# Attention strips: rows interleaved by four, query strips placed by transfers instead of selection products

**Profile.** One profiled execution on the slowest core, in us unless ns is written; L12 is line 12 of the kernel. 1 busy time (PEld: TensorE's weight loads), 2 busy tenths in 40 slices (PEclk: granted clock), 3 DMA queues, 4 the chain that ended last, 5 costly groups with the idle time before them and its releaser, 6 DMA issues.

```text
span 838.0 us, 17572 instructions
## 1 busy us (share of the span) xinstructions
PE 742.5 (89%) x5374; PEld 568.0 (68%) x5374; DVE 635.1 (76%) x1875; ACT 502.4 (60%) x990; POOL 399.2 (48%) x462
## 2 busy tenths in 40 slices
PE   6589999998988797987799999789999998997997
PEld 5477888887877686876688888545555555553775
DVE  5969765576588586779867786688888888884896
ACT  2745665565754665775466776355555555555796
POOL 5456776177002777510377760356775344555000
PEclk9689999999999999999999999899999999999899
DMA  9395689773113229212125220245555454441011
GB/s 315 107 315 182 220 295 255 264 225 86 39 51 97 70 67 370 56 28 66 51 69 154 85 69 14 77 114 135 146 135 142 118 172 123 119 124 27 13 39 51
DMA packets 96497, 106.57 MB, mean 127 GB/s; under 512 B 12724, under 2 KB 70468, under 8 KB 95127
## 3 DMA queue, kind: packets, MB, share of 16 engines
q1 hardware_dynamic: 76856, 78.04, 29.3%
q0 software_dynamic: 8608, 18.22, 8.5%
q10 hardware_dynamic: 10944, 9.18, 3.9%
HBM read 69.21 MB, written 36.18 MB: 126 GB/s over the span
## 4 chain that ended last, share of the span: by engine, by line
PE 49%; DVE 20%; POOL 11%; issue 9%; DMA 5%; ACT 4%; SPq 2%; DVEq 0%; ACTq 0%; POOLq 0%
POOL yg L657 5%; PE y_ps L2067 3%; PE y_ps L1937 3%; PE y_ps L2166 3%; PE hid_ps L2052 3%; PE hid_ps L2142 2%; PE hid_ps L2143 2%; PE tr_ps L2222 2%; PE hid_ps L2154 2%; POOL xr L648 2%; PE hid_ps L1925 2%; DVE negmax L1334 2%; PE hid_ps L2036 2%; DVE hl L1280 1%; POOL rstd L789 1%
## 5 line engine op out<-in xcount | busy, mean ns | idle before, releaser
L648 POOL DMA_INDIRECT xr<-b_tokens,idx_sb x70 | 67.3, 962 | 115.9 <-DVE idx_sb L909 94.7
L1937 PE MATMUL y_ps<-region,hh 128*128 x312 | 83.6, 345 | 11.6 <-DVE hl L1147 10.9
L1334 DVE TENSOR_REDUCE negmax<-hid_ps 128x4 f32<-128x512 f32 x128 | 85.6, 684 | 6.3 <-PE hid_ps L2143 5.9
L1147 DVE TENSOR_TENSOR hl<-hid_ps,hh 128x512 fp32r<-128x512 f32 x78 | 53.8, 690 | 46.9 <-ACT hh L1577 46.0
L657 POOL DMA_INDIRECT yg<-a_rows,idx_a x64 | 61.3, 958 | 39.5 <-issue 39.5
L679 POOL DMA_INDIRECT yg<-b_rows,idx_b x64 | 61.8, 966 | 37.9 <-issue 36.1
L2143 PE MATMUL hid_ps<-region 128*128 128x512 f32 x128 | 75.7, 594 | 0.0
L2067 PE MATMUL y_ps<-region,hh 128*128 x280 | 75.5, 347 | 0.1
L1571 ACT ACTIVATE zb<-hid_ps 128x512 f32<-128x512 f32 x78 | 46.4, 595 | 43.7 <-PE hid_ps L1917 41.9
L1937 PEld LDWEIGHTS y_ps<-region,hh 128*128 128x128 f32 x312 | 59.2, 190 | 18.3 <-issue 18.2
L1939 PE MATMUL y_ps<-region,hl 128*128 x312 | 69.7, 224 | 0.0
(11 more groups left out here) (359 smaller groups left out, 2296.1 us busy)
## 6 DMA issues: line engine op xcount, KB each, us to landing
region<-k_strips SPq DMA_DIRECT2D x128, 64.0 KB
region<-k_strips SPq DMA_DIRECT2D x32, 256.0 KB, 3.0
region<-hl SPq DMA_DIRECT2D x128, 64.0 KB
k_strips<-k_halves SPq DMA_DIRECT2D x24, 256.0 KB
region<-nought SPq DMA_DIRECT2D x6, 1024.0 KB, 14.0
a_rows<-yo SPq DMA_DIRECT2D x20, 256.0 KB, 3.4
b_rows<-yo SPq DMA_DIRECT2D x18, 256.0 KB, 2.1
staged<-a_w_in SPq DMA_DIRECT2D x16, 256.0 KB, 6.0
```

What stands on the lines that cost most here:

```text
L648: g.indirect_dma_start(xr[:, q % 3, j * RB:j * RB + w], None, src, bass.IndirectOffsetOnAxis(ap=rows.bitcast(U32), axis=0)).then_inc(x_til ...
L1334: v.tensor_reduce(negmax[:, s % 2, b, :], hid_ps[b % 2][:].rearrange("p (i k) -> p i k", i=HG), AX, ALU.max, negate=True).then_inc(c_max, 1)
L1937: t.matmul(y[:, c0:c0 + 2 * P], hh[:, n % 2, cs], w2a[:, bass.ds(e * (2 * FA) + c * 2 * P, 2 * P)], start=c == 0, stop=False)
```

**Timings so far.**

| what | before |
|---|---|
| time, median of 3 runs (lowest to highest) | 1050.04 us (1045.64 to 1051.05) |
| span of the profiled execution | 838.0 us |
| time of that execution | not among the recorded figures |
| busy over the span: TensorE, VectorE, ScalarE, GpSimd | 89%, 76%, 60%, 48% |
| busy from 610 to 640 us, of 30 us: TensorE, VectorE, ScalarE | 28.62, 25.88, 17.31 us |
| granted TensorE clock in that stretch; share of the DMA engines' time | 1.00; 0.52 |
| key strips of 256 KB loaded from 600 to 720 us | 17 |
| SyncE's idle time from 600 to 720 us, all waits | 10.8 + 3.4 + 2.5 + 0.5 us |
| first scores of stage C; GpSimd's reciprocal root that VectorE waits for | 531.38 us; 537.72 to 539.39 us |
| last row store of stage B issued | 532.19 us |

**Computes.**

```
def _L1_xattn_ref(q, k, v, Wq, Wk, Wv, bv, Wo, bo):     # q: layernorm(x), k = v: ctx_1024
    qh = (q @ Wq.T).reshape(Bq, Sq, 16, 8).transpose(0, 2, 1, 3)      # 16 heads of 8
    kh = (k @ Wk.T).reshape(Bq, Sq, 16, 8).transpose(0, 2, 1, 3)
    vh = (v @ Wv.T + bv).reshape(Bq, Sq, 16, 8).transpose(0, 2, 1, 3)
    scores = jnp.einsum('bhsd,bhtd->bhst', qh, kh) / np.sqrt(8)
    mask = jnp.triu(jnp.ones((Sq, Sq), dtype=bool), k=0).at[0, 0].set(False)
    probs = jax.nn.softmax(jnp.where(mask, -jnp.inf, scores), axis=-1)
    out = jnp.einsum('bhst,bhtd->bhsd', probs, vh)
    return out.transpose(0, 2, 1, 3).reshape(Bq, Sq, 128) @ Wo.T + bo
```

**Patch.** The four rows that belong to one feature (high, high or low, low or high, one or maximum) now lie side by side in a strip: row 4j + r in place of blocks of 8. With that a K strip is stored straight from SBUF in three strided stores per block, without the halves. A query strip is placed by three SyncE transfers from SBUF to SBUF, of 32 rows of 2 KB each, onto every fourth partition; the fourth rows are cleared once by GpSimd after stage B's last upward product. The selection matrices, the two products and ScalarE's copy are gone.

```diff
@@ SyncE, stage A
-                sp.dma_start(k_half[0, rows, :], k_hi[i % 2].bitcast(F32)).then_inc(k_st[i % 2], 16)
-                sp.dma_start(k_half[1, rows, :], k_lo[i % 2].bitcast(F32)).then_inc(k_st[i % 2], 16)
+                strips = k_img[b * SG * P:(b + 1) * SG * P, :].rearrange("(p r) c -> p r c", r=4)
+                for r, half in enumerate((k_hi, k_hi, k_lo)):
+                    sp.dma_start(strips[:, r, :], half[i % 2].bitcast(F32)).then_inc(k_st[i % 2], 16)
                 sp.dma_start(v_img[rows, :], v_out).then_inc(v_st, 16)
-
-            def lay_k(i):
-                b = KVB[i]
-                sp.wait_ge(k_st[i % 2], 32 * (i // 2 + 1))
-                for r in range(3):
-                    dst = k_img[b * SG * P:(b + 1) * SG * P, :].rearrange("(n r) c -> n r c", r=4 * HD)
-                    src = k_half[r // 2, b * P:(b + 1) * P, :].rearrange("(n r) c -> n r c", r=HD)
-                    sp.dma_start(dst[:, r * HD:(r + 1) * HD, :], src).then_inc(k_done, 16)
@@ SyncE, stage C
+            def place_q(s):
+                if s % SG == 0:
+                    sp.wait_ge(c_ql, s // SG + 1)
+                if s >= QPS:
+                    sp.wait_ge(c_qs, s - QPS + 1)
+                rows = slice(s % SG * 32, s % SG * 32 + 32)
+                for r, half in enumerate((headh, headl, headh)):
+                    sp.dma_start(qp[s % QPS][r:P:4, :].bitcast(F32), half[rows, :].bitcast(F32)).then_inc(q_in[s % QPS], 16)
+
+            sp.wait_ge(c_sel, 1)
+            for s in range(QPS):
+                place_q(s)
             sp.wait_ge(w_sel, weights_done(QA + QB - 1))
-            sp.wait_ge(b_up, NBT)
             load_v(0)
             load_v(1)
             for tau in range(-2, STEPS):
+                if QPS <= tau + 4 < STEPS:
+                    place_q(tau + 4)
@@ GpSimd
-            pool.wait_ge(a_down, NA)
-            g.memset(flat(place).bitcast(F32), 0.0).then_inc(c_sel, 1)
...
+            pool.wait_ge(b_up, NBT)
+            g.memset(region2[:, 2 * BT:(2 + QPS) * BT].bitcast(F32), 0.0).then_inc(c_sel, 1)
@@ ScalarE, stage C
-                if 0 <= tau + 4 < STEPS:
-                    eng.wait_ge(c_plq, tau + 5)
-                    if tau >= 0:
-                        eng.wait_ge(c_qs, tau + 1)
-                    a.activation(qp[(tau + 4) % QPS], cb_ps[:], ACT.Copy).then_inc(c_qp, 1)
@@ ScalarE, before the next block's query tile is overwritten
                         eng.wait_ge(c_pq, b + 1)
+                        for k in range(QPS):
+                            eng.wait_ge(q_in[k], 48 * b)
                         a.activation(headh, y_ps[1][:], ACT.Copy).then_inc(c_qh, 1)
@@ TensorE, stage C
-            def place_heads(s):
-
-                g = s % SG
-                t.matmul(cb_ps[:], place[:, 0, g, :], headh, start=True, stop=False)
-                t.matmul(cb_ps[:], place[:, 1, g, :], headl, start=False, stop=True).then_inc(c_plq, 1)
@@ TensorE, scores
                 if b == 0:
-                    eng.wait_ge(c_qp, s + 1)
+                    eng.wait_ge(q_in[s % QPS], 48 * (s // QPS + 1))
```

More of the change, by code:

```diff
@@ L69, in build @@
         brow = nc.dram_tensor("bias_rows", (3, EA * P), BF16, kind="Internal").ap()
-        k_half = nc.dram_tensor("k_halves", (2, NB * P, BT), F32, kind="Internal").ap()
         k_img = nc.dram_tensor("k_strips", (STEPS * P, BT), F32, kind="Internal").ap()
@@ L148, in build @@
         wch, wcl = part(region1, 54, 2 * P, 2, P), part(region1, 55, 2 * P, 2, P)
-        place = region1[:, 28 * BT:30 * BT].rearrange("p (w g r) -> p w g r", w=2, g=SG)
         headh, headl = part(region1, 30, BT), part(region1, 31, BT)
@@ L163, in build @@
         osb = cpad[:, 0:BT]
-        nmpad = brows[:, 2 * BT:3 * BT].rearrange("p (b h r) -> p b h r", b=NT, h=HG)
+        nmpad = brows[:, 2 * BT:3 * BT].rearrange("p (b h d r) -> p b h d r", b=NT, h=HG, d=HD)
         accT = yo
@@ L234, in build @@
         diag_clear = sem("diag_clear")
-        kv_mm, kv_hi, kv_lo, v_st, k_done = (sem(n) for n in ("kv_mm", "kv_hi", "kv_lo", "v_st", "k_done"))
+        kv_mm, kv_hi, kv_lo, v_st, k_ones = (sem(n) for n in ("kv_mm", "kv_hi", "kv_lo", "v_st", "k_ones"))
         k_st = [sem(f"k_st{k}") for k in range(2)]
@@ L244, in build @@
         c_pq, c_qh, c_ql, c_sel, c_folds = (sem(n) for n in ("c_pq", "c_qh", "c_ql", "c_sel", "c_folds"))
-        c_plq, c_qp, c_mask = (sem(n) for n in ("c_plq", "c_qp", "c_mask"))
+        c_mask = sem("c_mask")
+        q_in = [sem(f"q_in{k}") for k in range(QPS)]
         c_s1, c_max, c_nm, c_nmt, c_qs = (sem(n) for n in ("c_s1", "c_max", "c_nm", "c_nmt", "c_qs"))
@@ L519, in _ @@
                             load_ctx(i + 4)
-                        if i:
-                            lay_k(i - 1)
                 if q == 0:
[L523 to L526, removed]
+                    sp.dma_start(k_img.rearrange("(j r) c -> j r c", r=4)[:, 3, :],
+                                 bass.AP(c_ones.tensor, c_ones.offset, [[0, STEPS * HG], [BT, HD], [1, BT]])).then_inc(k_ones, 16)
                 if q == QA + 1:
@@ L531, in _ @@
                     sp.wait_ge(diag_clear, 16 * (KDS + QDS))
-                    sp.wait_ge(k_done, 16 + 48 * NB)
+                    sp.wait_ge(k_ones, 16)
+                    for k in range(2):
+                        sp.wait_ge(k_st[k], 48 * (NB // 2))
                     for k in range(3):
@@ L776, in power_d @@
                 g.tensor_tensor(d_rstd[:, b], d_veps[:, b], mhalf[:], ALU.pow).then_inc(rstd_ready, 1)
-            pool.wait_ge(c_sel, 5)
+            pool.wait_ge(c_sel, 2)
             pool.wait_ge(rstd_ready, 1)
@@ L1341, in split_max @@
                     eng.wait_ge(c_nmt, s)
-                link(v.tensor_copy(nmpad[:, :, :, 3 * HD], negmax[:, s % 2]))
-                v.tensor_tensor(nmpad[:, :, :, 3 * HD + 1], negmax[:, s % 2], nmpad[:, :, :, 3 * HD], ALU.subtract).then_inc(c_nm, 1)
+                link(v.tensor_copy(nmpad[:, :, :, 0, 3], negmax[:, s % 2]))
+                v.tensor_tensor(nmpad[:, :, :, 1, 3], negmax[:, s % 2], nmpad[:, :, :, 0, 3], ALU.subtract).then_inc(c_nm, 1)
             def shift_queries(s):
@@ L1639, in _ @@
                         if k >= NRAW_B - 2:
-                            eng.wait_ge(k_st[(k - NRAW_B) % 2], 32 * (NB // 2))
+                            eng.wait_ge(k_st[(k - NRAW_B) % 2], 48 * (NB // 2))
                         split_high(k)
@@ L1654, in _ @@
                         if i >= 2:
-                            eng.wait_ge(k_st[i % 2], 32 * (i // 2))
+                            eng.wait_ge(k_st[i % 2], 48 * (i // 2))
                         a.activation(k_hi[i % 2], cb_ps[:], ACT.Copy).then_inc(kv_hi, 1)
@@ L1723, in _ @@
                     a.activation(headh, cb_ps[:], ACT.Copy).then_inc(c_qh, 1)
-                elif T == 34:
-                    eng.wait_ge(c_plq, 1)
-                    a.activation(qp[0], cb_ps[:], ACT.Copy).then_inc(c_qp, 1)
             half_b(NBT - 1)
@@ L2128, in _ @@
                     mm3(cb_ps[:], wch[:, 0, :], wcl[:, 0, :], xTh[:, 0, :], xTl[:, 0, :]).then_inc(c_pq, 1)
[L2129 to L2132, removed]
             down_b(NBT - 1)
@@ L2177, in last_block_use @@
                     eng.wait_ge(x_updated, C0 + (tau - 7) // SG + 2)
-            eng.wait_ge(c_sel, 5)
+            eng.wait_ge(c_sel, 2)
             for tau in range(-3, STEPS + 3):
@@ L2192, in _ @@
                     for b in range(NT):
-                        ins = t.matmul(tr_ps[:, b * P:(b + 1) * P], nmpad[:, b].rearrange("p h r -> p (h r)"), ident16[:],
+                        ins = t.matmul(tr_ps[:, b * P:(b + 1) * P], nmpad[:, b].rearrange("p h d r -> p (h d r)"), ident16[:],
                                        start=True, stop=True)
@@ L2201, in _ @@
                     weigh_values(tau - 1, 3)
[L2202 to L2209, removed]
                 if 0 <= tau + 3 < STEPS:
@@ L2239, in _ @@
                 if tau == 25:
-                    eng.wait_ge(c_qp, tau + 5)
                     eng.wait_ge(c_folds, 4)
@@ L2270, in _ @@
                         eng.wait_ge(xTl_ready, C0 + b + 1)
-                        if b:
-                            eng.wait_ge(c_plq, SG * b)
                         mm3(y_ps[1][:], wch[:, 0, :], wcl[:, 0, :], xTh[:, b % 2, :], xTl[:, b % 2, :]).then_inc(c_pq, 1)
```

**Predicted.** The prediction took TensorE (95% busy) to set the attention stage's pace before, and SyncE's issue queue after. It summed +9 us in the steps and -3 us before them to 1056 us, range 1038 to 1068.

**Effect.** Run time went up by 2.6%.

The kernel became slower: 1077.51 us (1073.7 to 1078.24, 4 runs) against 1048.88 us (1045.64 to 1051.05, 4 runs) in the same comparison. The ratio is 1.0259, 95% interval 1.0228 to 1.029. The medians differ by 28.6 us, and the ratio makes it 27 us.

What follows compares the result with a forecast made beforehand.

Steps and rivals of the forecast that it cites:

- The pace passes from TensorE to SyncE's queue, so the kernel gets slower.: Attention stage: SyncE needs more than the 7.06 us step of before, saved TensorE time becomes idle; slower had chance 0.44.
- A new issue takes 0.33 to 0.45 us, three of them 1.1 to 1.4 us with gaps.: Attention steps: SyncE's price for the three added transfers, estimated from a 0.33 us store of 128 rows of 2 KB.
- SyncE's nine issues take 6.2 us a step, with the new ones 7.3 to 7.6.: Attention steps: SyncE's issuing time, read from one step at 664.30 to 670.50 us, would exceed the 7.06 us step.
- 28 steps, 7 to 15 us more, of which 3 to 4 us are absorbed.: Attention stage: SyncE's added time, partly absorbed by slack at the start and fewer issues in the last steps; counted +9 us.
- The products are worth 0.47 us of TensorE a step, 13 us in all if only TensorE sets the pace.: Attention steps: removing the two selection products would give back about 13 us over 28 steps, if only TensorE limited.
- The start of the stage is 4 us later, and little shows.: Attention start: SyncE reaches the first strips about 4 us later, hidden as VectorE waits for GpSimd's reciprocal root until 539 us.
- The copies that go give back 1 to 3 us in stage A.: Before the attention stage: 24 copies of 256 KB within device memory go, against eight more stores, saving 1 to 3 us.

Runs made afterwards that it cites:

- second trace: The kernel before, unchanged, profiled once more: span 1042.0 us in a run of 1043.8 us.
- first trace of before: The kernel before, unchanged, as first profiled for the prediction: span 838 us, not like the timed executions (1048.88 us).

**Why the prediction failed.**

The main cause of the outcome is SyncE's queue. The change gives it three more issues per step of 0.594 us each, so twelve where it had nine, and it becomes the slowest part of the attention stage (stage C): a step takes 7.95 us on average where it took 7.01, and 31 such steps cost 29.2 us, where the whole loss is 28.6 us by the medians. Issued from ScalarE's queue instead, the same transfers gave 1049.88 us; with a quarter of the bytes but the same number of issues from SyncE the time stayed at 1076.81 us; with two transfers per strip it was 1066.17 us, and with none after the first four strips 1050.49 us. The count of issues on SyncE sets the time, not the bytes of the strips. Some 7 of the 29.2 us fall into one step of 14.0 us, in which a strip issued behind 1 MB of loads for stage D took 5.87 us to land; what that landing adds to SyncE's lag no run separated.

- *The pace passes from TensorE to SyncE's queue, so the kernel gets slower.* Half right. It passes to SyncE, and the kernel got slower, which was given a chance of 0.44, but TensorE had not held the pace.
- *A new issue takes 0.33 to 0.45 us, three of them 1.1 to 1.4 us with gaps.* This is the step that failed. It was read off a store of 128 rows from SBUF to device memory, which took 0.33 us. The new transfers go from SBUF to SBUF, and their issue took 0.594 us, 1.80 us for three with the gaps between them. The trace of before already had the right row, shown below the list: the shifted queries (L554), also SBUF to SBUF and read from 32 partitions each, took 0.60 us to issue.
- *SyncE's nine issues take 6.2 us a step, with the new ones 7.3 to 7.6.* Two errors partly cancel. Over a longer stretch the nine took less: with 28.9 us of waits in 180 us, (180 - 28.9) / (180 / 7.01) = 5.9 us a step; the step quoted held one slow issue. After, (180 - 5.9) / (180 / 7.95) = 7.69 us, which is 1.8 us more, the three new issues. On top come 0.26 us a step in which SyncE still waits, mostly for a buffer, and which the sum left out.
- *28 steps, 7 to 15 us more, of which 3 to 4 us are absorbed.* Mis-sized: the term was +9 us and measured 29.2 us. The gap per step is 0.94 us on average, not 0.24 to 0.54, and no absorbed part shows. The two figures also give 3 to 12 us, whose middle is 7.5 and not 9; against 29.2 that matters little.
- *The products are worth 0.47 us of TensorE a step, 13 us in all if only TensorE sets the pace.* The condition does not hold. With no products and no placing transfers after the first four strips the kernel took 1050.49 us, ratio to before 1.0009, at 7.02 us a step. TensorE's busy time, 95% in the stretch that was read and 92% in the second trace, did not make its work the limit. What sets the 7.0 us stays open.
- *The start of the stage is 4 us later, and little shows.* Right: the first score begins 4.8 us behind stage B's last downward product instead of 0.2 us, but the first weighing product (probabilities times values) follows that downward product after 22.7 us instead of 22.0; the other runs that keep this start have 23.3 to 24.9.
- *The copies that go give back 1 to 3 us in stage A.* Not seen: with the direct K stores and the interleaved rows alone the ratio was 0.9992, interval 0.9963 to 1.0021. In the second trace of before TensorE is busy 190.13 of the 260 us from 100 to 360 us there, 73%, and not about 90% as in the first.

The row with the price, in the first trace of before (duration of an issue in ns, least, median, most):

```profile
L554 SPq DMA_DIRECT2D region<-hl x128: 585/601/1857, 541.8 to 756.7; - x128
```

The Trainium skill says in "DMA: Bandwidth & Descriptors", section "Issuing engines are not separate DMA queues", that starting transfers from several engines saves only the sequencer's time to start them, "which is usually small relative to the DMA itself". The traces agree for one transfer (0.59 us to issue, and the chain of after shows 3.57 us from issue to landing at 849.60 us). But what ScalarE's queue saved here, 28 us by the medians and 22 us by the ratios, came from that start time, since twelve such starts take 7.69 of a step's 7.95 us on SyncE.

**What to carry to other kernels.**

Before work moves to a queue that issues transfers, add up that queue's issues per step as one does busy time of an engine: the profile does not count them as busy time, yet here nine took 5.9 us of a 7.0 us step. Take the price of a new issue from the row nearest to it in source, destination and shape: here the shifted queries (0.60 us) and not the K store (0.33 us). And to see whether removed work was the limit, leave it and its replacement out once: here TensorE was busy 92% and still did not set the step.

**What was not expected of the hardware.**

The price of an issue did not follow the bytes: 594 ns for transfers of 64 KB and, with a quarter of the columns, of 16 KB, SBUF to SBUF, while stores of 256 KB to device memory took 433 ns, at the least 319. What sets the price no run shows: loads from device memory took 587 ns for a key strip of 256 KB, and 430 ns for the 288 KB of the values. The transfers that place a strip took 486 ns to issue from ScalarE's queue:

```profile
L1741 ACTq DMA_DIRECT2D region<-region x84: 477/486/1257, 751.1 to 946.3; - x84
```

SyncE goes on to the next issue as soon as one is through, with the data still on its way: after, a strip's third transfer begins its issue at 849.60 us and lands at 853.17, while SyncE begins its next issue at 850.31. The pieces of after's chain show 0.04 us between two issues, as from 867.90 to 867.94 us. This fits the Trainium skill, "Perfetto Trace Analysis", section "DMA Instruction — HWDGE (DVE, Sync)", by which the time that the profiler gives for such an instruction ends when the sequencer is free, and holds no data movement.

TensorE's granted clock is also lower: 0.94 on average from 780 to 960 us after, against 1.00, the upper of its two levels, in every stretch from 760 to 960 us in the second trace of before. TensorE waits for strips there, but with no placing transfers after the first four strips it was 0.94 too from 760 to 790 us, and 1.00 from there to 960. What the clock adds to the loss was not measured by itself.
